# A two-layer decoder on one core: input in halves, weight preparation in pieces, alternating half-row products, and the last two programs joined

### What is the reference?

```python
# layer 0
x = x + semantic_attention(ln(x))    # 16 heads; content scores and rotated scores, gated per head; causal softmax
x = x + cross(ln(x), ctx)            # sigmoid attention over ctx, no softmax
x = x + ternary_ffn(ln(x))           # weights rounded to -1, 0, 1 times mean|w|; activations rounded to 8 bits
# layer 1, slot attention, per head: q, k rotated; s = clip(ln(x) Ws1 Ws2 + bs2)
es, enz = exp(s), exp(-cumlogsumexp(s))
ok = enz * (causal(q @ k.T * scale) @ es)
qv = softmax(ok)
o = causal((qv * enz) @ es.T) @ v    # (qv * enz) @ es.T contracts over 64 slots
x = x + (rmsnorm(o) * gain * silu(g)) @ Wo.T
x = x + causal_cross(ln(x), ctx)     # 16 heads of 16 columns, softmax
# last network: integer weights, (w - 128) * scale
h = silu(ln(x) @ Wgate.T) * (ln(x) @ Wup.T)
x = x + h @ Wdown.T
```

### What does the change do?

1. The load of `x` is two DMAs, half the sequences each, with `ident` and the first weights between them. The table of -0.5 for the reciprocal root is a GpSimd memset and no DMA. The waits on the constants move to where they are used. ScalarE splits one weight part before the first transposes and the other three behind them.
2. The ternary weights, made in two parts of 2048 columns at the end of the first stage, are made in eight pieces of 2 x 256 columns, one per pair of heads, inside the loop. GpSimd's high and low parts of the slot weights likewise.
3. `out_of_slots` runs once per step instead of twice: its products alternate between rows 0 to 63 and rows 64 to 127, each half with its own bank. It stands behind the first half of the output projection.
4. Causal cross attention and last network are one program. The norm of the first half of the sequences (`norm ... 5, 0`) moves up: statistics on VectorE and reciprocal root on GpSimd at the end of step (3, 0), normalizing in step (3, 1), transposes and high and low parts in the last step. ScalarE touches Silu once in that step. The store is four DMAs, each behind its residual addition.

```diff
+sp.dma_start(x[:, 0:HB, :], a["x"][0:HB]...).then_inc(x_in[0], 16)
+sp.dma_start(ident[:, :], a["ident"]).then_inc(ident_in, 16)
 sp.dma_start(w_raw[:, :], a["w0"][0]).then_inc(w_in, 16)
+sp.dma_start(x[:, HB:B, :], a["x"][HB:B]...).then_inc(x_in[1], 16)
+pool.memset(norm.power[:, :], -0.5).then_inc(power_set, 1)
...
+def ternary(dve, p):
+    piece, part = bass.ds(p * 256, 256), w_round[:, 0:512].rearrange("p (i n) -> p i n", i=2)
+    ...
+    for i in range(2):
+        dve.tensor_scalar(part[:, i, :], w_f[:, i, piece], recip[:, i:i + 1], MAGIC, ALU.mult, ALU.add).then_inc(rounding, 1)
+    dve.wait_ge(rounding, p * 4 + 2)
+    dve.tensor_scalar(part, part, MAGIC, 1.0, ALU.subtract, ALU.min).then_inc(rounding, 1)
+    dve.wait_ge(rounding, p * 4 + 3)
+    dve.tensor_scalar(w_ternary[:, :, piece], part, -1.0, None, ALU.max).then_inc(rounding, 1)
...
+if proj and c:
+    ternary(dve, p)                                # VectorE, end of each step c = 1
+if proj:
+    slot_low(p) if c else slot_high(p)             # GpSimd, end of each step
...
 if attn:
-    out_of_slots(0)
 if tail:
     project_out(0)
 if attn:
-    out_of_slots(1)
+    out_of_slots()
...
+for b in range(HB):                                # in out_of_slots
+    cols = slice(b * S, (b + 1) * S)
+    for e in range(2):
+        rows = slice(e * M, (e + 1) * M)
+        last = pe.matmul(AA[e][:, cols], esT[h][rows, cols], qzT[rows, cols], start=True, stop=True)
+        if b == HB - 1:
+            last.then_inc(a_full, 1)
...
+if isinstance(p, int) and (p, c) == (B // 2 - 1, 0):   # GpSimd, causal cross
+    norm.pool(pool, 5, 0)
+if isinstance(p, int) and (p, c) == (B // 2 - 1, 1):
+    ...                                            # scales of the down weights, before: behind the loop
...
+if not begin:                                      # TensorE, last step
+    pe.wait_ge(shifted, GROUPS * B)
+    norm.tensor(pe, 5, 0, first=0)
...
-if isinstance(p, int) and (p, c) == (B // 2 - 1, 1):
+if isinstance(p, int) and (p, c) == (B // 2 - 1, 0):   # VectorE
     dve.wait_ge(finish_chain, 3 * HB)
     norm.vector_stats(dve, 5, 0)
...
+for j in range(B // 2):                            # SyncE
+    sp.wait_ge(added, j + 1)
+    sp.dma_start(out[2 * j:2 * j + 2].rearrange("b t d -> t b d"), x[:, 2 * j:2 * j + 2, :]).then_inc(stored, 16)
```

More of the change, by code:

```diff
@@ L180, in decoder @@
         one_rows = sb("one_rows", [128, 1])
+        head_rows = sb("head_rows", [128, 8])
         rope0 = sb("rope0", [128, 3, 128])
@@ L185, in decoder @@
         const_in = sem("const_in")
-        x_in = sem("x_in")
+        x_in = [sem(f"x{half}_in") for half in range(2)]
+        ident_in = sem("ident_in")
         ctx_in = sem("ctx_in")
         const_ready = sem("const_ready")
+        power_set = sem("power_set")
         def masks(dve):
-            dve.wait_ge(const_in, 6 * 16)
+            dve.wait_ge(ident_in, 16)
+            dve.wait_ge(const_in, 5 * 16)
             dve.tensor_copy(ident_h[:, :], ident[:, :]).then_inc(const_ready, 1)
@@ L259, in decoder @@
         rounding = sem("x0_rounding")
+        slot_piece = sem("a1_slot_piece")
         ffn0_in = [sem(f"x0_w{i}_in") for i in range(2)]
@@ L263, in decoder @@
         abs_done = sem("x0_abs")
[L265 to L271, removed]
-            else:
-                dve.tensor_scalar(w_ternary[:, i, :], w_round[:, :], -1.0, None, ALU.max).then_inc(rounding, 1)
+        def ternary(dve, p):
+            piece, part = bass.ds(p * 256, 256), w_round[:, 0:512].rearrange("p (i n) -> p i n", i=2)
+            if isinstance(p, int) and p == 0:
+                dve.wait_ge(mean_done, 2)
+            else:
+                dve.wait_ge(rounding, p * 4)
+            for i in range(2):
[4 more added lines that the diff above has]
+            dve.tensor_scalar(w_ternary[:, :, piece], part, -1.0, None, ALU.max).then_inc(rounding, 1)
         def semantic_attention(st):
@@ L338, in _ @@
                 def _(sp):
-                    sp.dma_start(x[:, :, :], a["x"].rearrange("b t d -> t b d")).then_inc(x_in, 16)
+                    sp.dma_start(x[:, 0:HB, :], a["x"][0:HB].rearrange("b t d -> t b d")).then_inc(x_in[0], 16)
+                    sp.dma_start(ident[:, :], a["ident"]).then_inc(ident_in, 16)
                     sp.dma_start(w_raw[:, :], a["w0"][0]).then_inc(w_in, 16)
-                    for t, n in ((ident, "ident"), (mask_f, "mask"), (mask_t, "mask_t"), (rope0, "rope0"),
-                                 (rope1, "rope1"), (norm.power, "power")):
+                    sp.dma_start(x[:, HB:B, :], a["x"][HB:B].rearrange("b t d -> t b d")).then_inc(x_in[1], 16)
+                    for t, n in ((rope0, "rope0"), (mask_f, "mask"), (mask_t, "mask_t"), (rope1, "rope1"), (head_rows, "head_rows")):
                         sp.dma_start(t.ap(), a[n]).then_inc(const_in, 16)
@@ L377, in slot_sides, with slot_high, slot_low @@
                         pool.wait_ge(ws2_done, 1)
[L379 to L391, removed]
+                    def slot_high(p):
+                        last = isinstance(p, int) and p == PAIRS - 1
+                        if isinstance(p, int) and p == 0:
+                            pool.wait_ge(slot_w_in, 16)
+                        cols, rows = bass.ds(p * 256, 256), bass.ds(p * 64 + 2048, 64)
+                        pool.tensor_copy(kept["w_hi"][:, cols], kept["w_raw"][:, cols]).then_inc(slot_piece, 1)
+                        done = pool.tensor_copy(kept["w_hi"][:, rows], kept["w_raw"][:, rows])
+                        done.then_inc(slot_hi_done, 4) if last else done.then_inc(slot_piece, 1)
+                    def slot_low(p):
+                        last = isinstance(p, int) and p == PAIRS - 1
+                        if last:
+                            pool.wait_ge(slot_hi_done, 4)
+                        pool.wait_ge(slot_piece, p * 4 + (1 if last else 2))
+                        cols, rows = bass.ds(p * 128, 128), bass.ds(p * 64 + 2048, 64)
+                        pool.tensor_tensor(kept["w_lo"][:, cols], kept["w_raw"][:, cols], kept["w_hi"][:, cols].bitcast(F32), ALU.subtract).then_inc(slot_piece, 1)
+                        done = pool.tensor_tensor(kept["w_lo"][:, rows], kept["w_raw"][:, rows], kept["w_hi"][:, rows].bitcast(F32), ALU.subtract)
+                        done.then_inc(slot_lo_done, 3) if last else done.then_inc(slot_piece, 1)
+                    pool.wait_ge(power_set, 1)
                     norm.pool(pool, 0, 0)
@@ L402, in times_sine @@
                             hold(pool, halves_swapped, p, 2, c, e)
+                            if is_first(p, c):
+                                pool.wait_ge(const_in, 5 * 16)
                             sw = by_batch(swapped[1][:, :])
@@ L425, in step @@
                             normalize(1)
-                        if attn and not proj:
-                            slot_high()
                         if proj and c == 0:
@@ L441, in step @@
                             slot_sides()
+                        if proj:
+                            slot_low(p) if c else slot_high(p)
                     over_three(pool, PAIRS, step)
                     norm.pool(pool, 1, 0)
-                    slot_low()
                 @block.scalar
@@ L453, in split_high @@
                         act.activation(part(w_hi, i), part(w_raw, i), ACT.Copy).then_inc(hi_done, 1)
-                    for i in (QK0, OUT, QK1, V):
+                    split_high(0, QK0)
+                    norm.scalar(act, 0, 0)
+                    for i in (OUT, QK1, V):
                         split_high(0, i)
-                    norm.scalar(act, 0, 0)
                     act.wait_ge(g_in, 16)
@@ L551, in _ @@
                 def _(dve):
-                    dve.wait_ge(x_in, 16)
+                    dve.wait_ge(x_in[0], 16)
                     norm.vector_stats(dve, 0, 0)
+                    dve.wait_ge(x_in[1], 16)
                     norm.vector_stats(dve, 0, 1)
@@ L615, in step @@
                             invert(1)
-                        if attn and not proj:
-                            ternary(dve, 0, 0)
                         if proj:
@@ L639, in step @@
                             norm.vector_stats(dve, 1, 0)
-                            ternary(dve, 0, 1)
-                            ternary(dve, 0, 2)
-                            ternary(dve, 1, 0)
                             norm.vector_apply(dve, 1, 0)
@@ L647, in _ @@
                 def _(pe):
-                    pe.wait_ge(const_in, 6 * 16)
+                    pe.wait_ge(ident_in, 16)
                     norm.tensor(pe, 0, 0)
@@ L904, in _ @@
                     norm.vector_apply(dve, 1, 1)
-                    ternary(dve, 1, 1)
-                    ternary(dve, 1, 2)
                     residual(0)
@@ L965, in go_up @@
                     def go_up(t):
-                        if t == 0:
-                            pe.wait_ge(rounding, 3)
```

(136 more changed lines are left out.)

### What does the profiler show before the change?

How to read it: one execution, slowest core, us unless ns; L and a number is a source line. 1 busy time by engine, 2 the same in 40 slices (tenths; PEclk the granted TensorE clock), 3 DMA queues, 4 the chain that set the end, 5 groups by cost and what they waited for, 6 DMA issues and landing times. The chain is left out here.

```text
span 966.1 us, 16464 instructions
## 1 busy us (share of the span) xinstructions
PE 874.3 (90%) x5355; PEld 732.7 (76%) x5358; DVE 702.7 (73%) x1170; ACT 566.5 (59%) x1367; POOL 510.9 (53%) x401
## 2 busy tenths in 40 slices
PE   3899999999996788999999999999999856997997
PEld 2788898898886566788888888888888643775674
DVE  5878787877868887888888888888888545667411
ACT  3776757666753555677777776777776433553310
POOL 2667657756655003566676666666666427453000
PEclk9999999999997899999999999999999877998899
DMA  9110011011000001010101010000100002000001
GB/s 302 56 45 34 10 43 43 0 43 43 12 1 1 0 2 55 1 56 1 54 0 54 0 54 0 36 18 6 48 1 12 1 4 92 1 1 1 0 1 44
DMA packets 9205, 28.45 MB, mean 29 GB/s; under 512 B 1584, under 2 KB 6256, under 8 KB 6864
## 3 DMA queue, kind: packets, MB, share of 16 engines
q1 hardware_dynamic: 9168, 27.98, 8.3%
HBM read 26.93 MB, written 1.05 MB: 29 GB/s over the span
## 5 line engine op out<-in xcount | busy, mean ns | idle before, releaser
L155 PE MATMUL bank<-xT_hi,a_w_hi 128*128 128x512 f32 x256 | 111.8, 437 | 3.4 <-DVE xT_lo L146 3.4
L155 PE MATMUL bank<-xT_hi,a_w_lo 128*128 128x512 f32 x256 | 102.3, 400 | 0.0
L155 PE MATMUL bank<-xT_lo,a_w_hi 128*128 128x512 f32 x256 | 102.1, 399 | 0.0
L1144 POOL TENSOR_TENSOR a_swapped<-a_swapped,rope 128x512 f32<-128x512 f32 x64 | 88.6, 1405 | 9.2 <-ACT a_swapped L1217 9.2
L155 PE MATMUL bank<-a_w_hi,xT_hi 128*128 128x256 f32 (+1 forms) x256 | 92.0, 360 | 1.3 <-DVE a_qT L1338 1.0
L404 POOL TENSOR_TENSOR a_swapped<-a_swapped,rope 128x512 f32<-128x512 f32 x32 | 49.1, 1535 | 75.7 <-ACT a_swapped L507 75.7
L155 PE MATMUL bank<-a_w_lo,xT_hi 128*128 128x256 f32 (+1 forms) x256 | 86.4, 338 | 0.0
L155 PE MATMUL bank<-a_w_hi,xT_lo 128*128 128x256 f32 (+1 forms) x256 | 86.4, 337 | 0.0
L1125 POOL TENSOR_TENSOR a_w_lo<-a_w_raw,a_w_hi 128x512 fp32r<-128x512 f32 (+1 forms) x30 | 48.1, 1603 | 30.7 <-ACT a_w_hi L1210 30.7
L116 POOL TENSOR_TENSOR ln_rstd<-ln_var_eps,ln_power 128x4 f32<-128x4 f32 x12 | 13.2, 1106 | 90.4 <-DVE ln_var_eps L110 80.9
L155 PEld LDWEIGHTS bank<-xT_hi,a_w_hi 128*128 128x128 f32 x256 | 48.9, 191 | 14.9 <-DVE a_qT L1338 4.7
(11 more groups left out here) (227 smaller groups left out, 2798.0 us busy)
## 6 DMA issues: line engine op xcount, KB each, us to landing
a_w_raw<-in_w SPq DMA_DIRECT2D x8, 1280.0 KB, 5.5
a_w_raw<-in_w SPq DMA_DIRECT2D x8, 1024.0 KB, 4.8
x_ffn_w<-in_ffn_w SPq DMA_DIRECT2D x2, 1024.0 KB, 10.9
x<-in_x SPq DMA_DIRECT2D x1, 1024.0 KB, 5.8
ctx<-in_ctx SPq DMA_DIRECT2D x1, 1024.0 KB, 18.0
out<-x SPq DMA_DIRECT2D x1, 1024.0 KB, 4.5
f_gate_int<-in_ffn_gate SPq DMA_DIRECT2D x1, 704.0 KB, 4.3
f_up_int<-in_ffn_up SPq DMA_DIRECT2D x1, 704.0 KB, 5.6
```

The lines of the kernel that those rows point to most:

```text
L155: last = pe.matmul(out, w, x, start=(kts[0] == 0 and i == 0), stop=(kts[-1] == KT - 1 and i == len(passes) - 1))
L1144: pool.tensor_tensor(sw, sw, rope1[:, 1:2, :].to_broadcast([128, HB, S]), ALU.mult).then_inc(sine_done, 1)
```

### How fast was the old version?

| what | value |
|---|---|
| median of 3 runs | 967.37 us (967.13 to 969.77) |
| profiled execution, its own time | 967.84 us |
| its span | 966.1 us |
| TensorE (PE) busy | 874.3 us, 90% |
| VectorE busy | 702.7 us, 73% |
| ScalarE busy | 566.5 us, 59% |
| GpSimd busy | 510.9 us, 53% |
| store of the whole `x`, issue to landing | 4.5 us |
| load of the whole `x`, issue to landing | 5.8 us |

### What happened to the run time?

The edit cost 1.4% of the run time.

The changed kernel takes 981.45 us (978.62 to 984.1, 4 runs) against 967.5 us; the ratio is 1.014, with a 95% interval of 1.0115 to 1.0164. It is slower by 1.4%, where 957 us was forecast.

What follows compares the result with a forecast made beforehand. The TensorE stream, busy 90% of the span, was taken as the bound. Start 3, border 5, slot stage 1, tail 0 and stores 2 gave 11 us, minus about 1 for weight pieces: 967.4 - 10 = 957 us, range 948 to 966.

Steps and rivals of the forecast that it cites:

- about 1 us for the weight pieces that VectorE and GpSimd now carry: Loop of the first stage: ternary and slot weight pieces moved inside were to take about 1 us off the gain.
- the weaker rival: Follow-up rival, loop of the first stage: GpSimd's slot weight pieces hold the normalized probabilities back; no chance given.
- The border of the first stage: End of the first stage: ternary work and weight splits move into the loop, so about 5 us disappear.
- The start: Kernel start: with half an input and a memset, the first product was expected about 3 us sooner than 18.77.
- The slot products: Slot stage: alternated half-row products could share time, but the mix waits for VectorE's masking; 1 us gained over all steps.
- The tail: Last network: closing the 6.51 us gap and about 8 us of waiting for late keys cancel, 0 us.
- the smaller gap: Before 894.14 in the kernel before: TensorE's gap of 6.51 us was expected to go.
- The gain at the low clock: Last network: its first products' 0.63 us at low clock should go, with half-clock products in the attention instead.
- The stores in pieces: End of the kernel: four-piece stores give about 2 us, since only the last piece lies behind the last addition.
- The path to slower: Half-row products do not overlap, each mix moves back about 0.6 us, late keys outweigh the closed gap: 970 us; slower 0.05.
- the key stall: Last batch's keys: GpSimd takes the reciprocal root first, keys come near 883, TensorE stands about 8 us.

### Why was the prediction wrong?

**Main cause: pieces of VectorE work were put where they wait for GpSimd, ahead of the row maximum that TensorE waits for.** The prediction took about 1 us off the gain for the weight pieces in the loop of the first stage, VectorE's ternary ones and GpSimd's for the slot weights. That loop became 27.7 us longer; with the ternary weights alone put back behind it, 4.6 us of that remained. The ternary work itself is short, but its four instructions run beside GpSimd's splits (the low parts of weights and of the attention's output) and last until these end: 4.6 us per pair of heads, where VectorE had 2.13 us idle. The row maximum comes late and TensorE stands about 2.6 us in a pair (20.2 us in nine places); behind that the granted clock is 0.5 (1.2 GHz), and twelve products take 2.45 us (167.45 to 169.90) that before took 1.48 us (154.49 to 155.97, at full clock). With the ternary weights back behind the loop and all else kept, the kernel took 958.2 us instead of 981.45 us, and the time from one pair to the next 34.0 us instead of 37.35 us. With pieces of 8 columns in place of 256, a thirty-second of the work, it was still about 37.0 us in most pairs, and three quarters of the ternary pieces' cost in the loop stayed. So the failed step is the term of "about 1 us for the weight pieces that VectorE and GpSimd now carry". It stood in the sum without a row behind it: how long VectorE is idle at that place, and what GpSimd runs there, were not looked at. The kernel before had shown such a wait, since four normalizations lasted 4.25 us beside GpSimd's splits and 1.38 us after the change without them.

A rule that fits is stated by the Trainium skill, "SBUF — State Buffer", section "Who interferes with whom": VectorE and GpSimd share a pair of ports, it is locked for a whole instruction, and an operation such as `tensor_scalar` in a two-port mode waits until the other is done. The ends of the instructions agree: with pieces of 8 columns the second and the third end at 158.51 and 159.75, GpSimd's splits at 158.49 and 159.72. The runs show that the instructions end together; the ports themselves they do not show.

**GpSimd's pieces of the slot weights were the weaker rival.** With them alone put back behind the loop the kernel took 990.84 us, more than with them inside. Beside the ternary pieces they even shorten VectorE's wait, since two short instructions (0.64 and 0.50 us) stand where a long split (1.48 us) would. Without the ternary pieces about 0.7 us per pair stands with them, by the 34.0 us that remained against 33.3 us before; a kernel with neither kind of piece in the loop was not run, so this share is read from the trace.

**That 958.2 us lies close to the 957 us forecast is luck.** In that kernel the first product came 1.2 us sooner (18.77 to 17.60) where 3 us were forecast, the slot stage took 366.8 us instead of 376.2 us where 1 us was forecast, and the loop of the first stage was still 4.6 us longer than before: misses on both sides nearly cancel.

**The border of the first stage: right.** About 5 us were forecast for taking the ternary work and the splits from between the two stages; the stretch from the last pair's output addition to the first slot masking became 5.8 us shorter (107.1 to 101.3 us). It takes 105.1 us with the ternary weights alone put back and 103.3 us with the slot weights' parts alone put back, so both had a part in it.

**The start: too high.** Forecast 3 us, gained 0.6 us (18.77 to 18.17). The statistics of the first half began at 4.32 instead of 6.55, but VectorE's order puts the second half's statistics before the first normalization, and that half landed behind the first weights; its statistics began at 11.40.

**The slot products: mechanism half right, size wrong.** It was forecast that two products on different halves of the rows might share the time, which they do (16 in 1.16 us), but that VectorE's masking would not come earlier, for a gain of 1 us. With the products put back to one half of the rows at a time, the kernel took 991.48 us, 10.0 us more. In a step of that kernel the mix begins 9.81 us after the running sum (the product with `mask_r`, 518.41 to 528.22), behind a wait of 0.27 us for VectorE; in the same step of the changed one it begins after 8.61 us (512.59 to 521.20), without a wait. The step that failed was to look at the start of the first masking alone: it moved by only 0.3 us, but the addition between the two maskings takes 0.81 us in place of 1.78 us in that step, so the second one comes 1.35 us after the first, not 2.30 us. That the addition is shorter because GpSimd's work falls elsewhere is read from the trace, not isolated. The Trainium skill, "TensorE: Matmul & The Clock Gate", section "Part 3: Packing small matmuls — row/col tiling", says that products on different row groups run at the same time; the 16 in 1.16 us agree.

**The tail: the stall was right, the balance a little off.** The keys of the last batch were forecast to be late by about 8 us, because GpSimd computes the reciprocal root first; TensorE waited 7.37 us. This, the smaller gap and the rest of that stretch came to a loss of 3.5 us instead of zero. The gain at the low clock did not come, since the first products of the last network still take 0.63 us. The stores in pieces gave about 2.6 us (from 5.2 to 2.6 us between the last addition's end and the end), where 2 us were forecast.

**The path to slower** was sought in the slot products, which were not to overlap, and in the key stall. The products overlapped, and the stretch of the key stall lost 3.5 us; the place that decided, the loop of the first stage, carried 1 us in the sum.

### What carries over to other kernels?

Before work is cut into pieces and put into a loop that TensorE fills, look at the one place where it will stand: how long the engine is idle there, what waits right behind it, and what its neighbour runs at that moment. Here a piece cost mostly what held it, and not what it computed; cut into eight, the work paid the hold eight times. A gain from overlapping products is read from the whole chain to the next product, every step of it, and not from the first link alone.

### What was unexpected of the hardware?

- A VectorE instruction over 8 columns lasted about 1.2 us beside GpSimd's splits of 1.28 us. The profile counts that wait as busy time: VectorE's busy time rose from 702.7 to 719.9 us though the weights that it rounds are the same, and no row of the ternary pieces names GpSimd as the releaser.
- Two such instructions in a row each waited for a GpSimd instruction of their own: with pieces of 8 columns the second began at 157.19, GpSimd's next split at 157.21, and it ended at 158.51, behind that split (158.49).
- A stall of 2.60 us was followed by products at half clock (0.50 between 169 and 171 us), so that it cost more than its length: the twelve products behind it took 0.97 us longer, and the next three (169.90 to 171.18, against 0.7 us at full clock) another 0.6 us.
